# Centring the softmax scores on TensorE, in PSUM, instead of on VectorE

## Chip, cores, metric

One NeuronCore of a Trainium2 chip runs the whole program. The metric is the device time of one execution in microseconds (us), the median of several runs.

## The reference

The input x is 2048 tokens by 128 features, fp32. The block is a pre-LayerNorm transformer block:

```
x = x + attention(layernorm(x))      # 16 heads of 8 features, causal window of 32 tokens
x = x + ffn(layernorm(x))            # 128 -> 512 -> 128, gelu

scores = einsum(q, k) / sqrt(8);  masked where j > i or i - j >= 32
attn   = softmax(scores)           # exp(scores - max) / sum
out    = attn @ v @ Wo + bo
```

W1 and W2 of the ffn each get an update first, scale times products of the normalised rows of tokens 1 to 16.

## The kernel before

**Tiling.** The sequence is cut in 8 chunks of 256 tokens. A chunk is 8 blocks of 32 queries, and 2 blocks make a *unit*, so there are 4 units in a chunk and 32 in all. A unit's scores fill one PSUM bank: 128 partitions (4 heads of a group by 32 queries) by 512 columns (2 blocks, 4 head groups, 64 keys: the block and the one before it). The matmuls of the scores run on bf16 parts of q and k, stacked so that one matmul of 128 rows adds products of several parts and the mask (-1e30) with them; each of the 8 results in a bank takes two such matmuls of 64 columns (L453).

**The life of a unit.** TensorE `scores` (16 matmuls, L453, into `bank_s[s % 2]`); VectorE `row_max` (L808: the negated maximum over each 64 keys, 8 numbers a partition); VectorE `subtract_max` (L815: bank plus negated maximum, into the SBUF tile `centred`); ScalarE `softmax_exp` (L666: exp of `centred` with the scale 1/sqrt(8), into `probs`); VectorE `turn_probs` (L824: a transpose in 32x32 blocks into `probsT`); TensorE `values` (32 fp32 matmuls, L474, into `bank_o`). Two units make a tile of 128 tokens, which VectorE normalises (L833, L838), TensorE transposes (`turn_att`, L516) and multiplies by Wo (`out_proj`, L520), and VectorE adds to x (L846).

**The order.** Each engine has its own instruction queue, in order, written out by hand as a function `step(turn, s)`: s counts the 8 units of a turn (two chunks), and the 4 turns run as turn 0, a loop of two, and the last turn. Step s of TensorE issues: `values` of unit s-3, `out_proj` or `turn_att`, every fourth step `turn_x` (L411) or `project` (q and k of a chunk two ahead, L417 and L418), then `scores` of unit s+1, then every fourth step `project_v` (L423). Step s of VectorE: `row_max(s)`, statistics of a finished tile or `denominators`, `subtract_max(s)`, in every fourth step `split_rest` (L789, L792), `turn_probs(s-2)`, `residual`, `normalise`, and in every fourth step `repeat_high` (L797 to L802). Step s of ScalarE: every fourth step `copy_xT`, then `softmax_exp(s-1)`, `copy_attT`, and in its steps `high`, `middle` and `spread_v` (16 small copies a chunk that lay V out for the matmuls, L649, recorded as L610). GpSimd makes the third bf16 parts and some of the LayerNorm; SyncE moves the bf16 parts through DRAM and back, stacked.

**The waits around the change.** There are two score banks, so `scores` of unit k has to wait until unit k-2 has left its bank: before, that is `centred_done`, VectorE's subtraction. `softmax_exp` waits for `centred_done` of its own unit. After the last turn TensorE goes on with the feed-forward part (L497 and L593), which does not touch the changed code.

Of the kernel before, what the change touches and what calls it, by code (L numbers as in the profile page):

```python
# [20 lines left out]
ACT = mybir.ActivationFunctionType  # L21
F32 = mybir.dt.float32
BF16 = mybir.dt.bfloat16
# [3 lines left out]
P = 128  # L27
# [3 lines left out]
NG = HEADS // GH  # L31
WIN = 32
# [4 lines left out]
UB = BLOCKS // UNITS  # L37
# [13 lines left out]
def block_kernel(nc, x, Wq, bq, Wk, bk, Wv, bv, Wo, bo, W1, b1, W2, b2, scale, out):  # L51
# [4 lines left out]
    SU = 2 * UNITS  # L56
# [5 lines left out]
    with ExitStack() as ctx:  # L62
        def sb(name, shape, dt=F32):
            return ctx.enter_context(nc.sbuf_tensor(name, shape, dt))

        def two(name, shape, dt=F32):
            return [sb(f"{name}{i}", shape, dt) for i in range(2)]

        def bank(name):
            return ctx.enter_context(nc.psum_tensor(name, [P, 512], F32))  # L70

        def sem(name):
            return ctx.enter_context(nc.semaphore(name))
# [17 lines left out]
        ident_bf = sb("ident_bf", [P, P], BF16)  # L91
# [21 lines left out]
        KS = two("KS", [P, 2, NG, KW], BF16)  # L113
        V = two("V", [P, BLOCKS + 1, NG, VC])
        negmax = two("negmax", [P, UB * NG])
        centred = two("centred", [P, UB * NG * 2 * WIN])
        probs = two("probs", [P, UB * NG * 2 * WIN])
        probsT = two("probsT", [P, UB, NG, 2, WIN])
        rden = sb("rden", [P, NG, GH])
# [14 lines left out]
        bank_s = [bank("bank_s0"), bank("bank_s1")]  # L134
# [21 lines left out]
        q_in, k_in = ([sem(f"{n}_in{i}") for i in range(2)] for n in "qk")  # L156
        stacked = [sem("stacked0"), sem("stacked1")]
        v_done, v_set, x_bo_done = sem("v_done"), sem("v_set"), sem("x_bo_done")
        s_ps, max_done, centred_done, probs_done, probsT_done, pv_ps = (
            sem(n) for n in ("s_ps", "max_done", "centred_done", "probs_done", "probsT_done", "pv_ps"))  # L160
        rden_done, att_done, attT_ps, attT_done, wo_ps, x1_done, st2_done, mv2_done = (
            sem(n) for n in ("rden_done", "att_done", "attT_ps", "attT_done", "wo_ps", "x1_done", "st2_done", "mv2_done"))
        var2_done, rstd2_done, xn2_done, x2T_ps, x2T_done = (
# [10 lines left out]
        def ge(eng, s, value):  # L174

            if not isinstance(value, int) or value > 0:
                eng.wait_ge(s, value)

        def by_query(bank_):

            return bank_[:, 0:CHUNK].rearrange("p (n q) -> p q n", q=WIN)

        def turns(eng, body):

            body(0)
            with eng.Fori(1, SUPER - 1) as turn:
                body(turn)
            body(SUPER - 1)
# [207 lines left out]
        def _(pe):  # L396
# [45 lines left out]
            def scores(turn, s):  # L442
                k, b, u = SU * turn + s, s // UNITS, s % UNITS
                if u == 0:
                    pe.wait_ge(stacked[b], STACKS * turn + STACKS)
                ge(pe, centred_done, k - 1)
                for i in range(UB):
                    j = UB * u + i
                    for g in range(NG):
                        dst = bank_s[s % 2][:, (i * NG + g) * 2 * WIN:(i * NG + g + 1) * 2 * WIN]  # L450

                        for o in range(2):
                            mm = nc.tensor.matmul(dst, QS[b][:, o, g].rearrange("p h t -> p (h t)")[:, j::BLOCKS],  # L453
                                                  KS[b][:, o, g, j * WIN:(j + 2) * WIN],
                                                  start=(o == 0), stop=(o == 1))
                mm.then_inc(s_ps, 1)

            def values(turn, s):
                k, b, u = SU * turn + s, s // UNITS, s % UNITS
# [62 lines left out]
            def step(turn, s, last):  # L522

                b, u = s // UNITS, s % UNITS
                first = isinstance(turn, int) and turn == 0
                p1 = projects(turn, b)
                tiles = SU // 2
                if not (first and s < 3) and s < SU + 3:
                    values(turn if s >= 3 else turn - 1, (s - 3) % SU)
                if s % 2 == 1 and not (first and s < 7):  # L530
                    out_proj(tiles * turn + (s - 7) // 2)
                if s % 2 == 0 and not (first and s < 6) and s < SU + 5:
                    turn_att(tiles * turn + (s - 6) // 2, (s - 6) // 2 % 2)
                if s < SU:
                    c = 2 * turn + b
                    if p1 and u == 0:
                        turn_x(c + 2, b)
                if s < SU and p1 and u == 1:
                    project(c + 2, b)
                if s + 1 < SU:  # L540
                    scores(turn, s + 1)
                elif s + 1 == SU and not last:
                    scores(turn + 1, 0)
                if s < SU:
                    if not (last and b == 1) and u == 2:
                        project_v(c + 1, 1 - b)

                if last and s == 2:
                    turn_x2(0)
                    even_tokens()  # L550
                if last and s == 5:
                    weight_update()
                if last and s in (7, 8, 9, 10):
                    up(0, s - 7)
                if last and s == 7:
                    turn_x2(1)
                if last and s in (11, 12):
                    up(1, s - 11)
# [49 lines left out]
        def _(act):  # L608
# [52 lines left out]

            def softmax_exp(turn, s):
                k = SU * turn + s
                act.wait_ge(centred_done, k + 1)
                ge(act, probsT_done, k - 1)
                nc.scalar.activation(probs[s % 2][:], centred[s % 2][:], ACT.Exp,  # L666
                                     scale=float(HD) ** -0.5).then_inc(probs_done, 1)

            def copy_attT(tile):
# [83 lines left out]
        def _(dve):  # L753
# [51 lines left out]
            def row_max(turn, s):  # L805
                k = SU * turn + s
                dve.wait_ge(s_ps, k + 1)
                nc.vector.tensor_reduce(negmax[s % 2][:], bank_s[s % 2][:].rearrange("p (a k) -> p a k", k=2 * WIN),  # L808
                                        AX.X, ALU.max, negate=True).then_inc(max_done, 1)

            def subtract_max(turn, s):
                k = SU * turn + s
                dve.wait_ge(max_done, k + 1)
                ge(dve, probs_done, k - 1)
                nc.vector.tensor_tensor(centred[s % 2][:].rearrange("p (a k) -> p a k", k=2 * WIN),  # L815
                                        bank_s[s % 2][:].rearrange("p (a k) -> p a k", k=2 * WIN),
                                        negmax[s % 2][:].unsqueeze(2).to_broadcast([P, UB * NG, 2 * WIN]),
                                        ALU.add).then_inc(centred_done, 1)

            def turn_probs(turn, s):  # L820
                k = SU * turn + s
# [85 lines left out]
            def step(turn, s, last):  # L907
                b, u = s // UNITS, s % UNITS
                first = isinstance(turn, int) and turn == 0
                p1 = projects(turn, b)  # L910
                tiles = SU // 2
                tile = tiles * turn + s // 2 - 4
                rows = s % 2 == 0 and not first
                out_tile = tiles * turn + (s - 5) // 2
                outs = s % 2 == 1 and not (first and s < 5) and s < SU + 4
                if rows:
                    dve.wait_ge(x1_done, tile + 1)
                if s < SU:
                    row_max(turn, s)
                if rows:  # L920
                    nc.vector.bn_stats(stats2[:, tile] if isinstance(tile, int) else stats2[:, bass.ds(tile, 1)],
                                       x1[:, tile]).then_inc(st2_done, 1)
                if outs:
                    denominators(out_tile, (s - 5) // 2 % 2)
                if s < SU:
                    subtract_max(turn, s)
                if s < SU and p1 and u == 2:
                    split_rest(2 * turn + b + 2, b)
                if not (first and s < 2) and s < SU + 2:
                    turn_probs(turn if s >= 2 else turn - 1, (s - 2) % SU)  # L930
                if s % 2 == 1 and not (first and s < 7):
                    residual(tiles * turn + (s - 7) // 2)
                if outs:
                    normalise(out_tile, (s - 5) // 2 % 2)
                if last and s in (0, 3):
                    ln2_var(s // 3)
                if last and s == 1:
                    ln2_norm(0)
                if last and s == 2:
                    copy_x2T(0)  # L940
                if last and s == 6:
                    update_weights()
                if last and s == 9:
                    copy_x2T(1)
                    ln2_var(2)
                if s < SU and p1 and u == 2:
                    repeat_high(2 * turn + b + 2, b)
# [47 lines left out]
```

## Time and profile before

| | |
|---|---|
| median of 3 runs | 155.36 us (155.30 to 155.66) |
| the profiled execution's own time | 155.66 us |
| its span, first to last instruction | 153.9 us |
| TensorE matmul busy | 131.9 us, 86% |
| VectorE busy | 109.1 us, 71% |
| ScalarE busy | 89.6 us, 58% |
| GpSimd busy | 51.5 us, 33% |

The time is 1.8 us more than the span: what lies around the instructions. TensorE's matmuls and weight loads are recorded apart and overlap. A matmul row's duration holds its latency, so that rows of a pipelined group overlap; what one more of them costs is read from the pitch of a group, not from the row's mean.

Read by stage: up to some 23 us the inputs, constants and the first chunks are prepared; from 23 to 39 us the pipeline of units fills; from 39 to 99 us it runs in a pattern that repeats every 12.1 us (one chunk, four units); then come a last chunk without projections, and from 118 us mostly the feed-forward part.

### The profile page before, as it was taken

The numbers are of one execution on the slowest core, as the hardware profiler recorded it, in microseconds if no ns is written. First come the engines' busy times: TensorE is split into PE (matmuls) and PEld (weight loads), VectorE is DVE, ScalarE is ACT, GpSimd is POOL, SyncE is SP. The second block draws the span as 40 slices with busy tenths as digits, with TensorE's granted clock in tenths as the row PEclk, the third lists the DMA queues.
The fourth block names the chain that finished last, engine by engine and source line by source line (L and its number), as shares of the span: only waits on it lengthen the run. The fifth ranks groups of instructions, "written<-read, shape, count | busy, mean of one in ns | idle before, by whom it ended". The sixth has DMA issues, their size and how long they took to land.

```text
span 153.9 us, 4925 instructions
## 1 busy us (share of the span) xinstructions
PE 131.9 (86%) x1859; PEld 112.1 (73%) x1859; DVE 109.1 (71%) x281; ACT 89.6 (58%) x256; POOL 51.5 (33%) x78
## 2 busy tenths in 40 slices
PE   0747087599999999998999998999899999999992
PEld 0415067499988888888888888999867557777792
DVE  6587959916799699699699879999988544111021
ACT  3337329976387677767767768739922755152500
POOL 6288838960051042023015003501900088500000
PEclk9999999857999999999999999999999999999999
DMA  1794897978217919817746935850000000020222
GB/s 48 194 270 152 267 279 259 232 284 209 68 48 260 239 43 326 213 51 277 190 114 255 222 103 200 240 144 4 0 4 0 6 0 0 4 68 7 62 60 76
DMA packets 27311, 21.08 MB, mean 137 GB/s; under 512 B 1303, under 2 KB 23070, under 8 KB 27294
## 3 DMA queue, kind: packets, MB, share of 16 engines
q1 hardware_dynamic: 27294, 20.85, 45.0%
q8 instruction: 11, 0.18, 0.5%
q14 instruction: 6, 0.05, 0.1%
HBM read 10.88 MB, written 9.96 MB: 135 GB/s over the span
## 4 chain that ended last, share of the span: by engine, by line
PE 53%; DVE 20%; ACT 10%; issue 9%; SPq 2%; DMA 2%; POOL 1%; DVEq 1%; ACTq 0%
PE bank_o L474 14%; PE bank_s L453 8%; PE bank_qk L593 5%; PE bank_s L497 4%; ACT V L610 4%; PE bank_qk L417 4%; PE bank_v L593 3%; DVE negmax L808 3%; PE bank_o L497 3%; DVE probsT L824 3%; PE bank_qk L418 3%; DVE k_parts L802 3%; DVE rest L789 2%; DVE rest L792 2%; DVE q_parts L797 2%
## 5 line engine op out<-in xcount | busy, mean ns | idle before, releaser
L474 PE MATMUL bank_o<-V,probsT 128*32 128x36 f32 x1024 | 37.3, 203 | 4.1 <-DVE probsT L824 3.9
L474 PEld LDWEIGHTS bank_o<-V,probsT 128*32 128x32 f32 x1024 | 33.8, 115 | 9.0 <-issue 5.7
L453 PEld LDWEIGHTS bank_s<-KS,QS 128*128 128x128 bf16 x512 | 35.8, 165 | 1.8 <-DVE centred L815 1.2
L453 PE MATMUL bank_s<-KS,QS 128*128 128x64 bf16 x512 | 35.5, 224 | 1.0 <-DVE centred L815 1.0
L808 DVE TENSOR_REDUCE negmax<-bank_s 128x8 f32<-128x512 f32 x32 | 21.9, 685 | 12.1 <-PE bank_s L453 12.1
L610 ACT ACTIVATE V<-bank_v 32x64 f32<-32x64 f32 x128 | 27.5, 214 | 1.5
L666 ACT ACTIVATE probs<-centred 128x512 f32<-128x512 f32 x32 | 20.0, 627 | 4.7 <-DVE probsT L824 4.3
L824 DVE STREAM_TRANSPOSE probsT<-probs 128x512 f32<-128x512 f32 x32 | 22.4, 701 | 0.2 <-issue 0.2
L280 POOL TENSOR_TENSOR q_parts<-rest,q_parts 128x256 bf16<-128x256 f32 x8 | 6.0, 747 | 49.2 <-ACT q_parts L610 49.2
L815 DVE TENSOR_TENSOR centred<-bank_s,negmax 128x512 f32<-128x512 f32 x32 | 21.3, 664 | 0.2
L610 ACT ACTIVATE attT<-bank_w,bias_cols 128x128 f32<-128x128 f32 x16 | 5.9, 370 | 15.2 <-PE bank_w L516 15.2
L367 POOL TENSOR_TENSOR rstd<-var,half 128x4 f32<-128x4 f32 x4 | 4.1, 1021 | 23.6 <-DVE var L855 23.6
L411 PE MATMUL bank_t<-ident,xn 128*128 128x128 f32 x16 | 4.1, 344 | 7.1 <-DVE xn L782 7.1
L610 ACT ACTIVATE q_parts<-bank_qk,bias_cols 128x256 bf16<-128x256 f32 x8 | 3.8, 474 | 10.8 <-PE bank_qk L418 10.8
L739 ACT ACTIVATE hidden<-bank_o,bias_cols 128x512 f32<-128x512 f32 x6 | 4.0, 686 | 8.7 <-PE bank_o L497 8.5
L417 PE MATMUL bank_qk<-xT,wq 128*128 128x256 f32 x16 | 7.2, 537 | 1.7 <-ACT xT L610 1.5
L411 PEld LDWEIGHTS bank_t<-ident,xn 128*128 128x128 f32 x16 | 2.1, 170 | 8.7 <-DVE xn L782 8.6
L265 POOL TENSOR_TENSOR rstd<-var,half 128x2 f32<-128x2 f32 (+2 forms) x4 | 6.0, 1493 | 6.2 <-DVE var L776 6.2
L964 DVE TENSOR_TENSOR y<-bank_qk,x_bo 128x512 f32<-128x512 f32 x2 | 1.4, 692 | 9.3 <-PE bank_qk L593 6.3
L423 PE MATMUL bank_v<-wv,xT 128*128 128x128 f32 x32 | 6.4, 332 | 1.6 <-ACT V L610 1.6
L593 PEld LDWEIGHTS bank_qk<-w2T,hidden 128*128 128x128 f32 x64 | 7.4, 192 | 0.5 <-issue 0.5
L497 PE MATMUL bank_s<-x2T,w1T 128*128 128x512 f32 x16 | 7.7, 593 | 0.0
(105 smaller groups left out, 215.8 us busy)
## 6 DMA issues: line engine op xcount, KB each, us to landing
k_scr<-k_parts SPq DMA_DIRECT2D x8, 576.0 KB, 4.3
KS<-k_scr SPq DMA_DIRECT2D x8, 576.0 KB, 4.6
q_scr<-q_parts SPq DMA_DIRECT2D x8, 512.0 KB, 3.3
QS<-q_scr SPq DMA_DIRECT2D x32, 128.0 KB, 3.0
x_sb<-in_L_attn_x_dram SPq DMA_DIRECT2D x1, 768.0 KB, 5.3
out_dram<-y SPq DMA_DIRECT2D x3, 256.0 KB, 2.3
w<-in_L_ffn_W_dram SPq DMA_DIRECT2D x2, 256.0 KB, 5.4
x_sb<-in_L_attn_x_dram SPq DMA_DIRECT2D x2, 128.0 KB, 2.4
```

The lines of the kernel that those rows point to most:

```text
L411: mm = nc.tensor.transpose(bank_t[:, t * P:(t + 1) * P], xn[b][:, t], ident[:])
L417: nc.tensor.matmul(bank_qk[:, 0:CHUNK], wq[:], xT[b][:], start=True, stop=True)
L423: mm = nc.tensor.matmul(bank_v[:, t * D:(t + 1) * D], xT[b][:, t * P:(t + 1) * P], wv[:], start=True, stop=True)
L453: mm = nc.tensor.matmul(dst, QS[b][:, o, g].rearrange("p h t -> p (h t)")[:, j::BLOCKS], KS[b][:, o, g, j * WIN:(j + 2) * WIN], start=(o = ...
L474: mm = nc.tensor.matmul(o[q * WIN:(q + 1) * WIN, g * VC:(g + 1) * VC], probsT[s % 2][:, i, g, w, :], V[b][:, j + w, g, :], start=(w == 0), ...
L497: nc.tensor.matmul(bank_h(f, c)[:], w1T[:, c * P:(c + 1) * P], x2T[f % 2][:], start=True, stop=True).then_inc(h_ps, 1)
L593: mm = nc.tensor.matmul(bank_y[:, t * D:(t + 1) * D], hidden[f % 2][:, c, t * P:(t + 1) * P], w2T[:, c], start=(c == 0), stop=(c == HC - 1))
L610: return nc.scalar.activation(dst, src, ACT.Identity, **kw)
L666: nc.scalar.activation(probs[s % 2][:], centred[s % 2][:], ACT.Exp, scale=float(HD) ** -0.5).then_inc(probs_done, 1)
L808: nc.vector.tensor_reduce(negmax[s % 2][:], bank_s[s % 2][:].rearrange("p (a k) -> p a k", k=2 * WIN), AX.X, ALU.max, negate=True).then_in ...
L815: nc.vector.tensor_tensor(centred[s % 2][:].rearrange("p (a k) -> p a k", k=2 * WIN), bank_s[s % 2][:].rearrange("p (a k) -> p a k", k=2 * ...
L824: nc.vector.transpose(probsT[s % 2][:].rearrange("p i g w q -> p (i g w q)"), probs[s % 2][:]).then_inc(probsT_done, 1)
```

## The change

`subtract_max` and the tile `centred` go. VectorE still takes the negated maximum in fp32, and then writes the part of it that its upper 16 bits don't hold as bf16 (`split_max`: `negmax_low` = `negmax` - upper half of `negmax`; 8 numbers a partition). TensorE adds both parts onto the scores in their bank (`centre`): two matmuls, each with the bf16 identity as weights and 512 moving columns, which are the 8 numbers, each repeated 64 times by a stride of zero; the first reads the upper halves of the fp32 words in place, with a step of 4 bytes. ScalarE's exponential reads the bank instead of an SBUF tile. So that the sums can be added to, only the first of the 16 score matmuls of a unit opens the bank.

In TensorE's queue `centre` of unit s-1 stands first in step s, ahead of `values` of unit s-3. `scores` of unit k now waits for the exponential of unit k-2 (`probs_done`) instead of VectorE's subtraction.

```
         def scores:
-                ge(pe, centred_done, k - 1)
+                ge(pe, probs_done, k - 1)
...
-                                                  start=(o == 0), stop=(o == 1))
+                                                  start=(i == 0 and g == 0 and o == 0), stop=False,
+                                                  skip_group_check=True)
                 mm.then_inc(s_ps, 1)
+
+            def centre(turn, s):
+
+                k = SU * turn + s
+                pe.wait_ge(max_parts, k + 1)
+                for part, last in ((high_half(negmax[s % 2]), False), (negmax_low[s % 2][:], True)):
+                    mm = nc.tensor.matmul(bank_s[s % 2][:].rearrange("p (a k) -> p a k", k=2 * WIN), ident_bf[:],
+                                          part.unsqueeze(2).to_broadcast([P, UB * NG, 2 * WIN]),
+                                          start=False, stop=last, skip_group_check=True)
+                mm.then_inc(centred_ps, 1)
...
         TensorE's step:
+                if not (first and s < 1) and s < SU + 1:
+                    centre(turn if s >= 1 else turn - 1, (s - 1) % SU)
                 if not (first and s < 3) and s < SU + 3:
                     values(turn if s >= 3 else turn - 1, (s - 3) % SU)
...
         ScalarE:
-                act.wait_ge(centred_done, k + 1)
+                act.wait_ge(centred_ps, k + 1)
                 ge(act, probsT_done, k - 1)
-                nc.scalar.activation(probs[s % 2][:], centred[s % 2][:], ACT.Exp,
+                nc.scalar.activation(probs[s % 2][:], bank_s[s % 2][:], ACT.Exp,
...
         VectorE:
                 dve.wait_ge(s_ps, k + 1)
+                ge(dve, centred_ps, k - 1)
                 (row_max as before)
-            def subtract_max(turn, s):
-                k = SU * turn + s
-                dve.wait_ge(max_done, k + 1)
-                ge(dve, probs_done, k - 1)
-                nc.vector.tensor_tensor(centred[s % 2][:].rearrange("p (a k) -> p a k", k=2 * WIN),
-                                        bank_s[s % 2][:].rearrange("p (a k) -> p a k", k=2 * WIN),
-                                        negmax[s % 2][:].unsqueeze(2).to_broadcast([P, UB * NG, 2 * WIN]),
-                                        ALU.add).then_inc(centred_done, 1)
+            def split_max(turn, s):
+
+                dve.wait_ge(max_done, SU * turn + s + 1)
+                nc.vector.tensor_tensor(negmax_low[s % 2][:], negmax[s % 2][:], high_half(negmax[s % 2]),
+                                        ALU.subtract).then_inc(max_parts, 1)
```

`split_max` stands in VectorE's step where `subtract_max` stood. `high_half(t)` is the bf16 view of an fp32 tile's upper halves, `t[:].bitcast(BF16)[:, 1::2]`.

## Rows read from the trace of the kernel before

**Rows 1.** The page: chain that ended last, shares by engine.
```profile
PE 53%; DVE 20%; ACT 10%; issue 9%; SPq 2%; DMA 2%; POOL 1%; DVEq 1%; ACTq 0%
```

**Rows 2.** By stretch: length, busy of PE, PEld, DVE, ACT, POOL, clock, DMA share, GB/s.
```profile
63.00:75.15 12.15, 11.34 (x208) 10.46 (x208) 10.75 (x26) 8.84 (x29) 2.61 (x4) 1.00 0.56 180
75.15:87.20 12.05, 11.34 (x208) 10.47 (x208) 10.51 (x26) 8.82 (x29) 2.60 (x4) 1.00 0.67 199
...
99.20:109.00 9.80, 9.14 (x175) 8.62 (x172) 9.71 (x29) 6.70 (x24) 3.13 (x3) 1.00 0.28 71
109.00:118.00 9.00, 8.95 (x142) 7.04 (x143) 7.98 (x19) 4.03 (x13) 2.42 (x3) 1.00 0.01 2
```

**Rows 3.** Waits from 38.9 to 99.2 us: total, times, longest.
```profile
PE bank_o L474 <- DVE probsT L824: 3.3, 10, 0.4
...
PEld bank_qk L417 <- ACT xT L610: 1.2, 4, 0.3
```

**Rows 4.** The chain in order of time: start, us, what.
```profile
75.85 0.43 PE bank_qk L418 x2
76.28 0.95 PE bank_s L453 x16
77.23 1.06 PE bank_o L474 x32
...
98.78 0.42 PE bank_w L520 x2
...
101.20 0.26 PE bank_w L516
...
125.03 0.22 PE bank_w L520 x2
...
127.30 1.72 PE bank_s L497 x4
```

**Rows 5.** Groups of instructions, shapes apart: busy, mean ns, idle before.
```profile
L808 DVE TENSOR_REDUCE negmax<-bank_s 128x8 f32<-128x512 f32 x32 | 21.9, 685 | 12.1 <-PE bank_s L453 12.1
L815 DVE TENSOR_TENSOR centred<-bank_s,negmax 128x512 f32<-128x512 f32 x32 | 21.3, 664 | 0.2
L666 ACT ACTIVATE probs<-centred 128x512 f32<-128x512 f32 x32 | 20.0, 627 | 4.7 <-DVE probsT L824 4.3 <-DVE centred L815 0.2
...
L497 PE MATMUL bank_s<-x2T,w1T 128*128 128x512 f32 x16 | 7.7, 593 | 0.0
...
L593 PE MATMUL bank_v<-w2T,hidden 128*128 128x128 f32 x48 | 5.7, 275 | 0.0
...
L739 ACT ACTIVATE hidden<-bank_s,bias_cols 128x512 f32<-128x512 f32 x8 | 5.4, 687 | 1.2 <-PE bank_s L497 1.2
...
L833 DVE RECIPROCAL rden<-bank_o 128x16 f32<-128x16 f32 x16 | 3.9, 247 | 0.8 <-PE bank_o L474 0.6
...
L855 DVE TENSOR_SCALAR var<-mv 128x4 f32<-128x4 f32 x4 | 0.7, 170 | 0.1
```

**Rows 6.** TensorE's groups from 3.6 to 9 us, shapes apart.
```profile
L418 PE MATMUL bank_qk<-xT,wk 128*128 128x256 f32 x2 | 1.1, 634 | 0.0
...
L437 PE MATMUL bank_o<-band,select 64*128 64x256 bf16 x2 | 0.7, 369 | 0.0
```

**Rows 7.** The timeline while the pipeline fills.
```profile
26.28 0.64 ACT L666 ACTIVATE probs<-centred 128x512 f32<-128x512 f32 x1 [0.19 <-DVE centred L815]
26.30 1.17 PE L453 MATMUL bank_s<-KS,QS 128*128 128x64 bf16 x16 [0.84 <-DVE centred L815]
...
28.57 1.82 ACT L610 ACTIVATE V<-bank_v 32x64 f32<-32x64 f32 x8
30.44 1.23 PE L423 MATMUL bank_v<-wv,xT 128*128 128x128 f32 x4 [1.64 <-ACT V L610]
31.59 1.91 PE L474 MATMUL bank_o<-V,probsT 128*32 128x36 f32 x32
```

**Rows 8.** Busy time of one stretch, columns as in rows 2.
```profile
30.44:36.40 5.96, 5.96 (x85) 5.52 (x85) 2.74 (x5) 5.00 (x19) 3.02 (x2) 0.50 0.74 263
```

More of the change, by code:

```diff
@@ L115, in block_kernel @@
         negmax = two("negmax", [P, UB * NG])
-        centred = two("centred", [P, UB * NG * 2 * WIN])
+        negmax_low = two("negmax_low", [P, UB * NG], BF16)
         probs = two("probs", [P, UB * NG * 2 * WIN])
@@ L158, in block_kernel @@
         v_done, v_set, x_bo_done = sem("v_done"), sem("v_set"), sem("x_bo_done")
-        s_ps, max_done, centred_done, probs_done, probsT_done, pv_ps = (
-            sem(n) for n in ("s_ps", "max_done", "centred_done", "probs_done", "probsT_done", "pv_ps"))
+        s_ps, max_done, max_parts, centred_ps, probs_done, probsT_done, pv_ps = (
+            sem(n) for n in ("s_ps", "max_done", "max_parts", "centred_ps", "probs_done", "probsT_done",
+                             "pv_ps"))
         rden_done, att_done, attT_ps, attT_done, wo_ps, x1_done, st2_done, mv2_done = (
@@ L181, in by_query, with high_half @@
             return bank_[:, 0:CHUNK].rearrange("p (n q) -> p q n", q=WIN)
+        def high_half(t):
+            return t[:].bitcast(BF16)[:, 1::2]
         def turns(eng, body):
@@ L925, in step @@
                 if s < SU:
-                    subtract_max(turn, s)
+                    split_max(turn, s)
                 if s < SU and p1 and u == 2:
```

## The prediction

> **What bounds the kernel now.** I read first the chain that ended last: over half of it is TensorE's [rows 1]. Then, as shares over the span mix stages, busy time by stretch. In the repeating pattern (39 to 99 us, five periods of four units) TensorE is busy 11.34 us of 12.15 and of 12.05, VectorE 10.5 to 10.75, ScalarE 8.8 [rows 2]. TensorE is the bound, and VectorE is what makes it wait now and then: its ten waits on the transpose sum to 3.3 us over the five periods, and four of its weight loads wait 1.2 us on ScalarE's xT [rows 3]. Between such waits its groups follow one another without a gap: in order of time, the chain has project, scores and values, each starting where the last ended [rows 4]. So per period TensorE idles 12.10 - 11.34 = 0.76 us, and no relief of another engine can give more than that. In the last chunk VectorE is the full one (9.71 of 9.80 us), but TensorE idles only 0.66 there; from 109 us TensorE is full again (8.95 of 9.00) [rows 2]. Before 39 us the pipeline fills, and TensorE does wait for others, ScalarE and VectorE both [rows 7, 8].
>
> **VectorE's part.** 32 subtractions of 664 ns go [rows 5]. For each comes an operation on 8 numbers a partition. None of that shape with two inputs is in the trace; the nearest are 170 ns (4 numbers) and 247 ns (16 numbers) [rows 5]. I take 0.2 us, ends 0.17 and 0.25. VectorE sheds 4 x (0.66 - 0.2) = 1.8 us a period, and falls from 10.6 to 8.8 busy. Its worth is the stalls that it ends, at most the 0.76 us.
>
> **TensorE's part: 64 matmuls of 512 bf16 columns.** The trace has no such matmul at full clock. Bounds for one:
> - Above: two fp32 matmuls of 512 columns, four instructions, took 1.72 us: 0.43 each [rows 4].
> - Below: of 256 columns, fp32 took 634 ns and bf16 369 ns in the same early stretch [rows 6]. An estimate from these needs the fixed latency in a row: 275 ns at 128 and 593 at 512 fp32 columns [rows 5] leave 169 ns at none. Off both, bf16 has (369 - 169)/(634 - 169) = 0.43 of fp32's price per column, and 512 columns cost 0.43 x 0.43 = 0.19 us.
> - I take 0.215, half of fp32's, near the lower end, since the bf16 row stands there.
>
> A centring is two of these, 0.43, and the first load of the identity. The second load hides behind the first matmul, and that of the next group behind the second. The first comes behind short score matmuls: a pair of load and matmul takes 0.95/16 = 0.06 us there [rows 4], so I add 0.05: 0.48 a unit. More is possible: behind a `values` group two 128-column matmuls of out_proj take 0.42 us, and later, between long matmuls, 0.22 [rows 4]; a change of group can cost 0.2 us. Ends of a centring: 0.38 and 0.63. The price of fp32 columns (0.9 us) is a rival below.
>
> One rule bears on this price. The Trainium skill, TensorE: Matmul & The Clock Gate, section Back-to-back issue gap, gives 216 ns for an isolated 512-column gap at full clock, and 131 ns per matmul sustained with weight loads pipelined. The first would make a centring 0.43 us and the sum stays as it is; the second would make it 0.26 us and speaks for a smaller loss. The fp32 passes here, back to back with their loads, show no such discount: 0.43 us each, every time [rows 4].
>
> **Where it lies.** TensorE's queue is in order and full, so each centring is path. Per period 4 x 0.48 = 1.92 us come in. The idle 0.76 goes: `values` waited for transposes that queue behind the subtractions, and VectorE now has 13.3 us for 8.8 us of work; `project` waited for xT behind ScalarE's V copies, and these have time too. What is late next is nothing else: net +1.16 a period, five times +5.8.
>
> **The waits added.** Centring of unit s-1 waits for `split_max`, and behind it in TensorE's queue stand `values`, `out_proj` or `turn_att`, and `scores`. The scores of s-1 are finished a whole step (3 us) before; row_max (0.69 [rows 5]), tile statistics and `split_max` end 1.2 to 1.5 us after them, so it waits for nothing in the pattern. `scores` of s+1 now waits for the exponential of s-1: its result latency (0.1 to 0.2) and 0.63 [rows 5], some 0.85 us behind the centring, while `values` (1.05) and `turn_att` (0.26) or more stand between [rows 4]: 0.45 us spare if ScalarE is free. The exponential itself reads PSUM now. With an SBUF source it takes 627 ns; a function with a PSUM source takes 687 [rows 5]; the bound on the other side is a saving of as much. I take nothing: at +-0.06 us it lies within the spare time. VectorE's new wait before row_max is met by order, since scores of s came after the centring of s-2. SyncE's and GpSimd's queues get nothing; DMA loads wait on TensorE's scores, a period ahead.
>
> **The fill (to 39 us).** Scores of unit 2 started at 26.30, when the subtraction was done; the exponential ran to 26.92 [rows 7]. After: `split_max` at 25.7, centring to 26.3, exponential at the same time as now, but scores 2 wait to its end: +0.65. The second exponential waits for centring 1, which stands behind scores 2: 28.6 for 28.0, and so ScalarE's V copies (28.57, 1.82 us) and `project_v` (30.44) move by 0.7 [rows 7]. Centring 2 stands behind `project_v`, and the exponential of unit 2, the next V copies and xT move with it. To the first project of the pattern I count that 0.7, centring 2 at the one clock or the other (0.46 to 0.9) and 0.48 for the fifth: +1.6 to 2.1, I take +1.9. The clock makes this uncertain. TensorE idled 1.64 us before 30.44 [rows 7], and from there to 36.40 the granted clock was 0.50, of its two levels the 1.2 GHz one [rows 8]; the `values` there took 1.91 us for 1.06 later [rows 4, 7]. After the change the idle time is cut up by centrings. If the fall stays out, some 1.5 us come back: +0.4; if it lasts longer, +2.6.
>
> **The last chunk and after.** Seven centrings are left after 99.2 us: 3.36. The idle 0.66 + 0.05 [rows 2] goes: +2.65. The feed-forward part is as before.
>
> **Sum.** 1.9 + 5.8 + 2.65 = 10.35 us on the profiled execution: a span of 164.3, a time of 166.0 beside its own 155.66. That execution was 0.3 above the median of 155.36, so the forecast is 165.7. Low end of the terms: centring 0.38, fill +0.4: 5 x (1.52 - 0.76) + 2.66 - 0.71 + 0.4 = 6.2, so 161.5. High end: centring 0.63, fill +2.6: 5 x (2.52 - 0.76) + 4.41 - 0.71 + 2.6 = 15.1, so 170.5.
>
> **Rivals.**
> - *The bank ring closes through ScalarE.* `scores` waits for an exponential that queues behind V copies (1.82 us at a stretch [rows 7]) or `middle`. For it: such waits show in the fill, and both score banks are now held longer, by centring and exponential. Against: ScalarE is busy 8.8 us of a period that becomes 13.3 [rows 2]. It decides where an exponential starts over 0.45 us after its centring; at two waits of 0.4 us a period, and as much at the end, +5: 170.5.
> - *A centring costs like fp32,* 2 x 0.43 and the load, 0.9 us, through the repeated columns or the 4-byte step of the upper halves. For it: nothing here reads so. Against: a repeated band is what the 369 ns row reads [rows 6]. 5 x (3.6 - 0.76) + 6.3 - 0.71 + 3 = 22.8: 178.
> - *Centrings hide in TensorE.* Below 0.38 us each, in loads and matmuls that overlap more than I think; at 0.26: 5 x (1.04 - 0.76) + 1.82 - 0.71 + 1 = 3.5: 159. Rows 4 speak against it.
> - *VectorE was the bound (faster).* TensorE's rows would be stretched by waiting, its true work far under 11.34 us a period. VectorE's shed 1.8 us would then set the pace: it decides where TensorE's work plus 1.92 is under 12.1, so under 10.2. At 9.5 the period is 11.4: 5 x -0.7, the last chunk -0.9, the fill +1.0: 152. Against: scores take 0.95 and `values` 1.05 to 1.06 in the pattern, wherever they follow on, waited for or not [rows 4].
> - *The change doesn't do what it says* would need the old subtraction to stay; it is gone from VectorE's list.
>
> **Chances.** Forecast with its terms 0.70, ring 0.11, fp32 price 0.05, hidden centrings 0.09, VectorE bound 0.05. The range of the time is 160.5 to 171: the forecast's ends, the ring's price, and part of the hidden case; under 2 in 10 is left out. About 0.3% is what a measurement of this kernel can tell from no change. Faster 0.04 (most of the VectorE bound), within 0.3% 0.02 (the tails of the last two cases), slower 0.94.
>
> **What the profile after would show.** The page: 64 more matmuls on TensorE, a VectorE some 15 us less busy, a negmax_low row of 0.17 to 0.25. Pattern: a period of 13.3 us with TensorE idle under 0.2 and no waits on the transpose; in the chain of waits, pieces of two centring matmuls of 0.43 to 0.5. The ring would show as TensorE's score loads waiting on ScalarE's probs in the pattern. The fill: score matmuls waiting on probs, V copies 0.7 later. I am wrong if the period is under 12.5 or over 14, or if TensorE still idles 0.7 in it.

## The result and the profile after

The changed kernel takes 164.82 us (median of 4 runs, 164.21 to 165.49), the kernel before 155.51 in the runs beside it: a ratio of 1.0599, 95% interval 1.054 to 1.0658. It is slower by 9.3 us. Forecast were 165.7, in a range of 160.5 to 171.

The page after, its busy times and the chain by engine (before: [rows 1] and the table above them). TensorE's share of the chain went from 53% to 80%, VectorE's from 20% to 5%: one queue now sets nearly every step.

```profile
span 162.8 us, 5053 instructions
PE 145.1 (89%) x1923; PEld 113.8 (70%) x1923; DVE 99.5 (61%) x281; ACT 89.3 (55%) x256; POOL 51.0 (31%) x78
...
PE 80%; ACT 7%; DVE 5%; issue 2%; SPq 2%; DMA 1%; POOL 1%; DVEq 0%
```

The new and the changed instructions, by form (busy, mean ns, idle before). They answer to the subtraction and the exponential of [rows 5]. A centring matmul's mean of 395 ns holds its latency; its pitch is in the next view.

```profile
L684 ACT ACTIVATE probs<-bank_s 128x512 f32<-128x512 f32 x32 | 19.1, 598 | 22.4 <-PE bank_s L469 22.3
...
L469 PE MATMUL bank_s<-negmax,ident_bf 128*128 128x512 bf16 x32 | 12.6, 395 | 0.1
L469 PE MATMUL bank_s<-negmax_low,ident_bf 128*128 128x512 bf16 x32 | 12.6, 395 | 0.0
L833 DVE TENSOR_TENSOR negmax_low<-negmax 128x8 bf16<-128x8 f32 x32 | 11.3, 352 | 0.2
```

Part of one period in the chain of waits (start, us, what). Two projections, scores, a centring (0.43 us for its two matmuls), values: every piece starts where the last one ended, and no other engine stands between. Against [rows 4] the groups have kept their pitch, 0.95 and 1.05 us.

```profile
66.40 0.43 PE bank_qk L422 x2
66.83 0.43 PE bank_qk L423 x2
67.27 0.95 PE bank_s L458 x16
68.22 0.43 PE bank_s L469 x2
68.65 1.05 PE bank_o L490 x32
69.71 0.26 PE bank_w L532
69.97 0.94 PE bank_s L458 x16
70.91 0.53 PE bank_v L428 x4
```

Busy time by stretch (length; TensorE's matmuls, its loads, VectorE, ScalarE, GpSimd; clock, DMA). Periods of 12.70 us with TensorE busy in all of them, against 12.15 with 11.34 in [rows 2]; VectorE fell from 10.6 to 9.0.

```profile
54.12:66.83 12.71, 12.71 (x218) 10.67 (x217) 8.81 (x26) 8.83 (x28) 2.56 (x4) 1.00 0.63 186
66.83:79.53 12.70, 12.70 (x218) 10.66 (x217) 9.03 (x27) 8.83 (x28) 2.53 (x4) 1.00 0.65 193
```

TensorE's waits on compute engines over the whole span (total, times, longest). The waits on the transpose, 3.3 us in the pattern alone before [rows 3], are down to 0.8 in all; in their place stand waits of the scores on the exponential.

```profile
PEld bank_s L458 <- ACT probs L684: 3.9, 5, 1.2
...
PE bank_s L458 <- ACT probs L684: 2.2, 3, 0.8
...
PEld bank_o L490 <- DVE probsT L840: 0.8, 2, 0.4
```

None of the waits on the exponential lies in the pattern (40.8 to 98 us): two are in the fill, three in the last chunk.

**Where the 8.9 us of span lie.** Four marks in the chain cut every kernel's span: the start of the first projection of the pattern, that of the fifth, four periods later, and the first feed-forward matmul (before: L417, L417, L497). I call the stretches fill, loop, tail and rest. The table has the later runs too.

| kernel | fill | loop | tail | rest | span |
|---|---|---|---|---|---|
| before | 38.87 | 48.36 | 29.81 | 36.9 | 153.9 |
| changed | 40.80 | 51.01 | 33.73 | 37.3 | 162.8 |
| e5: before, scores wait for the exponential | 38.55 | 48.97 | 31.50 | 36.8 | 155.8 |
| e2: before, zeros added by two matmuls | 38.61 | 50.76 | 31.89 | 36.8 | 158.1 |
| e11: both | 38.47 | 50.76 | 33.54 | 36.8 | 159.6 |

The change cost 1.9 us in the fill, 2.65 in the loop, 3.9 in the tail, and 0.4 behind it, where the last centring stands after the first feed-forward matmul.

Not all fills can be set side by side. From 28 to 37 us the mean granted clock was 0.62 in the kernel before, in the changed kernel and in e5, with a stretch at 0.50 in each; in e2 and e11 it was 1.00. Loop and tail ran at 1.00 in all five.

### The profile page after: what moved, and what is told of

Read it like the earlier page. It is cut to its first block, busy times and chain, and to the rows that moved or that the text cites. A ratio compares the mean times of both kernels' runs of the same rounds, so it can differ in the third digit from the quotient of the medians.

```text
span 162.8 us, 5053 instructions
## 1 busy us (share of the span) xinstructions
PE 145.1 (89%) x1923; PEld 113.8 (70%) x1923; DVE 99.5 (61%) x281; ACT 89.3 (55%) x256; POOL 51.0 (31%) x78
## 4 chain that ended last, share of the span: by engine, by line
PE 80%; ACT 7%; DVE 5%; issue 2%; SPq 2%; DMA 1%; POOL 1%; DVEq 0%
PE bank_o L490 20%; PE bank_s L458 16%; PE bank_s L469 9%; PE bank_qk L611 4%; PE bank_s L513 4%; PE bank_w L536 3%; PE bank_v L611 3%; PE bank_o L513 3%; PE bank_qk L422 3%; ACT V L628 3%; PE bank_v L428 3%; PE bank_w L532 2%; PE bank_qk L423 2%; PE bank_t L416 2%; DMA x_sb<-in_L_attn_x_dram 1%
## 5 line engine op out<-in xcount | busy, mean ns | idle before, releaser
L490 PEld LDWEIGHTS bank_o<-V,probsT 128*32 128x32 f32 x1024 | 33.1, 114 | 15.1 <-issue 14.2
L490 PE MATMUL bank_o<-V,probsT 128*32 128x36 f32 x1024 | 36.8, 201 | 0.0
L684 ACT ACTIVATE probs<-bank_s 128x512 f32<-128x512 f32 x32 | 19.1, 598 | 22.4 <-PE bank_s L469 22.3
L469 PE MATMUL bank_s<-negmax,ident_bf 128*128 128x512 bf16 x32 | 12.6, 395 | 0.1
L469 PE MATMUL bank_s<-negmax_low,ident_bf 128*128 128x512 bf16 x32 | 12.6, 395 | 0.0
L628 ACT ACTIVATE attT<-bank_w,bias_cols 128x128 f32<-128x128 f32 x16 | 5.9, 369 | 11.4 <-PE bank_w L532 11.4
L833 DVE TENSOR_TENSOR negmax_low<-negmax 128x8 bf16<-128x8 f32 x32 | 11.3, 352 | 0.2
L862 DVE TENSOR_TENSOR x<-bank_w,x_bo 128x128 f32<-128x128 f32 (+1 forms) x16 | 4.6, 286 | 9.1 <-PE bank_w L536 9.0
L422 PE MATMUL bank_qk<-xT,wq 128*128 128x256 f32 x16 | 6.7, 512 | 1.2 <-ACT xT L628 1.2
```

What stands on the lines that cost most here:

```text
L422: nc.tensor.matmul(bank_qk[:, 0:CHUNK], wq[:], xT[b][:], start=True, stop=True)
L469: mm = nc.tensor.matmul(bank_s[s % 2][:].rearrange("p (a k) -> p a k", k=2 * WIN), ident_bf[:], part.unsqueeze(2).to_broadcast([P, UB * NG ...
L490: mm = nc.tensor.matmul(o[q * WIN:(q + 1) * WIN, g * VC:(g + 1) * VC], probsT[s % 2][:, i, g, w, :], V[b][:, j + w, g, :], start=(w == 0), ...
L628: return nc.scalar.activation(dst, src, ACT.Identity, **kw)
L684: nc.scalar.activation(probs[s % 2][:], bank_s[s % 2][:], ACT.Exp, scale=float(HD) ** -0.5).then_inc(probs_done, 1)
L833: nc.vector.tensor_tensor(negmax_low[s % 2][:], negmax[s % 2][:], high_half(negmax[s % 2]), ALU.subtract).then_inc(max_parts, 1)
```

## The experiments

After the result my theory was: TensorE's queue is the path and a centring costs 0.43 us of it; VectorE's relief ended idle time and restarts. The rivals: the longer bank ring (scores wait for the exponential) carries much of the loss; or the place of the centring in TensorE's queue does.

**e1, no centring.** VectorE's part and the new wait, without TensorE's part.

```
-                if not (first and s < 1) and s < SU + 1:
-                    centre(turn if s >= 1 else turn - 1, (s - 1) % SU)
...
-                act.wait_ge(centred_ps, k + 1)
+                act.wait_ge(max_parts, k + 1)
```

> The changed kernel without its 64 centring matmuls (the subtraction of the maximum is left out; the exponential waits for split_max). VectorE's relief and the new wait of scores on the exponential stay, TensorE's added work goes. Theory (each centring is 0.43 us of TensorE's path, and VectorE's relief ends restarts worth 1.16 us a period, not the 0.76 of idle time): period 12.70 - 1.73 = 10.97 us, time 164.8 - 32 x 0.43 = 151.0, between 150 and 152. Rival 1 (relief is worth only the idle 0.76): period 11.34, time 152.5 to 153. Rival 2 (much of the loss is the bank ring through ScalarE, not the matmuls): over 153.5, with score loads waiting on probs in the pattern.

Measured: 153.49 us, ratio 0.9892 (0.9858 to 0.9926). The period came to 11.5 us, not 10.97:

```profile
61.62:73.09 11.47, 11.31 (x209) 10.47 (x209) 9.16 (x26) 8.71 (x29) 2.60 (x4) 1.00 0.66 203
73.09:84.52 11.43, 11.31 (x208) 10.48 (x208) 9.05 (x26) 8.71 (x29) 2.60 (x4) 1.00 0.66 194
```

VectorE's relief alone is worth 0.6 us a period. The waits on the transpose are gone, but with a shorter period `project` still waits for xT behind ScalarE's V copies (the chain's piece is 0.70 us as before, 0.43 in the changed kernel). My 10.97 wrongly took every restart as ended. In the tail nothing was won (30.5 us for 29.8): scores waited for exponentials there, as rival 2 had it, though it put them in the pattern. These waits are over half of what TensorE's loads waited for the exponential over e1's span (4.0 us). The rows from 95 to 120 us (total, times, longest):

```profile
PEld bank_s L458 <- ACT probs L682: 2.4, 2, 1.7
PE bank_s L458 <- ACT probs L682: 2.0, 2, 1.5
```

**e2, TensorE's part alone.**

```
+                for last in (False, True):
+                    mm = nc.tensor.matmul(bank_s[s % 2][:].rearrange("p (a k) -> p a k", k=2 * WIN), ident_bf[:],
+                                          zero8[:].unsqueeze(2).to_broadcast([P, UB * NG, 2 * WIN]),
+                                          start=False, stop=last, skip_group_check=True)
                 mm.then_inc(s_ps, 1)
```

> The kernel before, VectorE's subtraction and all, with two 512-column bf16 matmuls of zeros added onto each unit's scores at their end: TensorE's part alone. Theory (TensorE's queue has 10.94 us of own work a period, 12.67 with the zeros, and the waits on VectorE would have vanished behind it in any case): period 12.7 to 13.0, time 163 to 166, the same as the changed kernel within 1%. Rival (the waits on the transpose stay, so the relief of VectorE gave back 1.16 us a period): period 13.8, time 155.5 + 32 x 0.43 = 169.3.

Measured: 159.73 us, ratio 1.0283 (1.0247 to 1.032), below both. The loop is as the theory had it, a period of 12.64 with TensorE busy throughout and VectorE at its old 10.6:

```profile
51.46:64.08 12.62, 12.62 (x217) 10.74 (x217) 10.62 (x26) 8.90 (x29) 2.60 (x4) 1.00 0.51 158
64.08:76.72 12.64, 12.64 (x218) 10.76 (x217) 10.68 (x26) 8.74 (x29) 2.60 (x4) 1.00 0.72 207
```

So VectorE's relief gives nothing back in the changed kernel's pattern: behind 1.7 us more of TensorE's work the waits vanish with or without it. What the theory had wrong is the rest. The same matmuls cost 2.1 us in the tail, where the changed kernel pays 3.9. In the fill e2 is at 38.61 us for 38.87, but at a clock of 1.00 for 0.62, so that this does not show what the matmuls cost there. Loop and tail of e2 carry 4.5 us of the changed kernel's 8.9; the rest comes from how the centring is tied in, and from what the matmuls themselves cost in the fill.

**e3, one matmul of the two.**

```
-                for part, last in ((high_half(negmax[s % 2]), False), (negmax_low[s % 2][:], True)):
+                for part, last in ((high_half(negmax[s % 2]), True),):
```

> The changed kernel with the first centring matmul only (the low part of the maximum is not added). Theory (TensorE's queue is the path and a matmul of 512 bf16 columns costs 0.215 us of it): 164.8 - 32 x 0.215 = 157.9, period 11.84. Rival 1 (a change of group or the wait costs more than the columns, so that the second matmul is not half the price): under 0.15 us each, 160 or more. Rival 2 (the ring through ScalarE sets the last chunk): half of its 1.2 us of waits goes as well, 157.3.

Measured: 158.92 us, ratio 1.0263 (1.0224 to 1.0303): 1 us above the theory. In the chain the one matmul is 0.22 us, half of the pair, which rules rival 1 out for the queue itself:

```profile
67.58 0.53 PE bank_v L428 x4
68.11 0.22 PE bank_s L469
68.32 1.05 PE bank_o L490 x32
```

The period fell to 12.0, not 11.84, because shortening it uncovered the wait on xT again: `project`'s first piece was 0.55 to 0.62 us.

**e4, one maximum per partition.** Neither engine does the centring; ScalarE's bias does.

```
-        centred = two("centred", [P, UB * NG * 2 * WIN])
+        shift_by = two("shift_by", [P, 1])
...
-                ge(pe, centred_done, k - 1)
+                ge(pe, probs_done, k - 1)
...
+                nc.scalar.activation(probs[s % 2][:], bank_s[s % 2][:], ACT.Exp, bias=shift_by[s % 2][:],
...
         row_max: negmax is [P, 1], over bank_s[s % 2][:]
         subtract_max:
+                nc.vector.tensor_scalar(shift_by[s % 2][:], negmax[s % 2][:], float(HD) ** -0.5, None,
+                                        ALU.mult).then_inc(centred_done, 1)
```

> The kernel before, but one maximum per partition over all 512 columns instead of eight (a softmax is the same for any shift that is the same for its keys), scaled by an operation on one number a partition and given to the exponential as its bias; ScalarE reads the bank, scores wait for the exponential. Neither VectorE's subtraction nor TensorE's centring. Theory: as e1, TensorE bound with a period of 10.97, time 150 to 152, if the bias costs ScalarE under 0.1 us a unit. Rival (the exponential with a bias from PSUM takes 0.69 instead of 0.60 and closes the bank ring): 153 to 155.

Measured: 153.59 us, ratio 0.9888 (0.9832 to 0.9944). Fill and loop gained, 37.63 us and periods of 11.4, but the tail went from 29.8 to 32.3. Scores waited there for exponentials that stood behind V copies and token pairs in ScalarE's queue. These are rows of e4's timeline (start, us):

```profile
103.70 1.81 ACT L610 ACTIVATE V<-bank_v 32x64 f32<-32x64 f32 x8
105.54 1.14 ACT L610 ACTIVATE pair<-bank_qk,pick 128x128 f32<-128x128 f32 x4
106.56 1.28 ACT L666 ACTIVATE probs<-bank_s,shift_by 128x512 f32<-128x512 f32 x2
...
107.32 1.15 PE L453 MATMUL bank_s<-KS,QS 128*128 128x64 bf16 x16 [1.62 <-ACT probs L666]
```

The wait is not all of it. Behind it the granted clock in e4's profile was 0.50 from 109 to 112 us, and TensorE's groups took longer in the chain, here a half of `weight_update`, first before and then in e4:

```profile
112.46 0.86 PE bank_qk L510 x2
```

```profile
109.89 1.71 PE bank_qk L510 x2
```

With the groups on either side (1.42 us for 0.94, 1.35 for 1.05) that makes 1.6 of the tail's 2.5 us.

**e5, the ring alone,** and **e11, ring and zeros.**

```
-                ge(pe, centred_done, k - 1)
+                ge(pe, probs_done, k - 1)
```

> The kernel before with one wait changed: scores of unit k wait for the exponential of k-2, not for VectorE's subtraction. The ring alone, with no centring matmul. The zeros of e2 cost 4.8 us and the changed kernel 9.3, so 4.5 us come from how the change is tied in, 2.2 of them in the fill and 1.8 in the tail. Theory A (the longer bank ring is most of it): 157 to 158.5. Theory B (what costs is that a centring waits its turn in TensorE's queue, so that the exponential and all of ScalarE's work behind it come late; the ring alone adds little where the exponential is early): 155.0 to 156.5, the fill's first project at 38.9 to 39.3 as before, at most 1 us in the tail, where exponentials queue behind V copies.

> The kernel before with both: the zeros of e2 (+4.8 us) and the wait on the exponential of e5 (+2.2). If the causes add: 161.5 to 162.3, and what is left to the changed kernel's 164.8 is the place of the centring in the queue. If TensorE's longer period hides the ring: 160, and the place in the queue is nearly all of the rest.

Measured: e5 157.08 us, ratio 1.0116 (1.0069 to 1.0164); e11 161.22, ratio 1.0382 (1.0359 to 1.0405). e5 fell at theory A's lower edge. Its place speaks against A in the fill (38.55 us for 38.87, at the same mean clock of 0.62) and for it in the tail (31.50 for 29.81). One wait in the loop, 0.8 us, was on a load of KS. e11 lies between its two expectations: on e2 the ring adds 1% more, all of it in the tail (33.54 for 31.89 us). e11's tail is the changed kernel's in size, 33.54 against 33.73. The spans differ by 3.2 us: 2.3 of it in the fill, where e11 ran at the full clock and the changed kernel did not (e6 and e10 below put this at 1.0), 0.25 in the loop, 0.2 in the tail, and the rest by the one late centring.

**e6, the same centring earlier in TensorE's queue.**

```
                 elif s + 1 == SU and not last:
                     scores(turn + 1, 0)
+                if s < SU:
+                    centre(turn, s)
                 if s < SU:
                     if not (last and b == 1) and u == 2:
                         project_v(c + 1, 1 - b)
```

> The changed kernel with the centring of unit s moved up in TensorE's queue: behind the scores of s+1 and ahead of project_v, weight_update and turn_x2, where it stood behind them and first in the next step. Same work. Theory B (its place in the queue makes ScalarE late in the fill, where it stands behind project_v): exponential of unit 2 1.3 us or more earlier, first project at 39.3 to 39.8 for 40.80, time 162 to 163.3. Theory A (ring): 164 to 165, no change.

Measured: 163.24 us, ratio 1.0535 (1.0491 to 1.0578), inside theory B's band, though the interval touches that of the changed kernel. The fill took 39.40 us for 40.80. Most of that is the clock and not the order. e10 below has e6's program up to the last turn, and its fill took 40.40; the rows of the two differ in the granted clock, 1.00 in e6 and 0.50 in e10:

```profile
28.00:34.00 6.00, 4.72 (x72) 3.50 (x71) 4.31 (x6) 4.91 (x19) 5.41 (x6) 1.00 0.95 280
```

and e10:

```profile
28.00:34.00 6.00, 5.31 (x49) 3.48 (x48) 3.81 (x6) 4.01 (x15) 5.40 (x6) 0.50 0.92 283
```

So the clock is worth 1.0 us of this fill, and the earlier centring 0.4 (40.40 for 40.80). The order does show in the distance from the first exponential to the third. It is 4.1 us before (26.28 to 30.41) and 6.9 in the changed kernel (26.28 to 33.16), 4.8 in e6, and 5.5 in e10 at the slow clock; but in e6 and e10 the first exponential starts 0.8 us later, at 27.05. In the changed kernel the third exponential (the row at 33.16) waits for a centring that stands behind `project_v`, and that behind V copies; ScalarE is idle for 2.16 us:

```profile
31.05 1.22 PE L428 MATMUL bank_v<-wv,xT 128*128 128x128 f32 x4 [0.65 <-ACT V L628]
...
32.06 0.63 PE L469 MATMUL bank_s<-negmax,ident_bf 128*128 128x512 bf16 x1
...
33.16 0.60 ACT L684 ACTIVATE probs<-bank_s 128x512 f32<-128x512 f32 x1 [2.16 <-PE bank_s L469]
```

In e6 the exponential follows the V copies at once:

```profile
29.96 1.82 ACT L628 ACTIVATE V<-bank_v 32x64 f32<-32x64 f32 x8
31.81 0.60 ACT L684 ACTIVATE probs<-bank_s 128x512 f32<-128x512 f32 x1
```

In e10, at 0.50, it waits 0.29 us:

```profile
32.52 0.60 ACT L684 ACTIVATE probs<-bank_s 128x512 f32<-128x512 f32 x1 [0.29 <-PE bank_s L469]
```

**e7, V copies one step later, in every turn,** on the changed kernel; **e8,** the same on e4.

```
-                    if not (first and b == 0) and u == 0:
-                        spread_v(turn, b, 1)
...
                     if p1 and u == 1:
                         high(turn + 1, b)
+                    if not (first and b == 0) and u == 1:
+                        spread_v(turn, b, 1)
```

> The changed kernel with ScalarE's second half of V copies (8 copies, 1.82 us) issued one step later, behind that step's exponential instead of ahead of it. Same work. If the waits of scores on the exponential in the last chunk (1.2 us) come from these copies: 163.3 to 163.8. If they come from the centring's place in TensorE's queue: 164.5 to 165.

> The one-maximum kernel of e4 (153.6) with the V copies one step later. In e4 scores wait 2.2 us on exponentials that stand behind V copies and token pairs in the last chunk, and the projections wait for xT behind V copies, 0.3 a period. If both go: 150 to 151.5. If only the xT waits go: 152.3.

Both came out slower, against both expectations: 169.00 us, ratio 1.0895 (1.0832 to 1.0958), and 160.90, ratio 1.0398 (1.0344 to 1.0453). The move brought the ring into the pattern, with periods of 13.8 us in e7. e7's chain shows how:

```profile
69.85 0.36 ACT k_parts L628
...
70.24 0.22 ACT V L628
...
72.08 0.61 ACT probs L684
...
72.73 1.17 PE bank_s L458 x16
73.90 0.53 PE bank_v L428 x4
```

The copies wait behind `high`, which waits for TensorE's projection, and the next step's exponential then stands behind all of them. A ring that costs nothing in the pattern (no wait in the changed kernel) costs 1 us a period after a change of ScalarE's order alone: what spare time it had, it had for that order only. In e8 the granted clock fell in the pattern as well, to a mean of 0.94, so that its time is not the ring's alone.

**e9, e4 with the new order in the last turn only,** and **e10,** the same on e6.

```
-                    if not (first and b == 0) and u == 0:
+                    if not (first and b == 0) and u == 0 and not last:
                         spread_v(turn, b, 1)
...
-                    if last and s == 4:
+                    if last and s == 5:
                         token_pairs(1, pair2)
+                    if last and u == 1:
+                        spread_v(turn, b, 1)
```

> The one-maximum kernel of e4 with ScalarE's order changed in the last turn alone: the 8 V copies and the second token pairs come one step later, behind the exponential, instead of ahead of it. If the tail's 2.5 us over the kernel before (32.3 for 29.8 us from the last loop project to the first feed-forward matmul) are scores that wait for exponentials behind these: tail 30 to 30.5, time 151 to 151.7. If not: 153.6, as e4.

> The changed kernel with the centring moved up (e6, 163.2) and the same order of ScalarE in the last turn as e9. The ring's share of the changed kernel's loss is then gone: tail 32.2 us for 33.9, time 161.3 to 162. If the ring costs nothing there: 163.2.

Measured: e9 151.56 us, ratio 0.9771 (0.9745 to 0.9796), as expected, with a tail of 29.2 us (from 83.52 to 112.70) for e4's 32.3, of which 1.6 was the clock. It is the fastest kernel of the study, 3.6 us under the kernel before. It asks more of the data: a partition's eight rows share one shift, and a row whose own maximum lies far enough under the largest of them would lose its sum to underflow. That follows from the arithmetic; no run here has such data. e10 gave 163.00, ratio 1.0504 (1.0477 to 1.0532), not the 161.3 to 162: its tail is 33.3 us for e6's 33.9. The waits of scores on the exponential are gone from it, as expected. But `weight_update` (L524), which also waits for the V copies, now finds them late (waits from 96 to 127 us: total, times, longest):

```profile
PE bank_v L524 <- ACT V L628: 0.8, 1, 0.8
```

Without these 0.8 us the tail would be 32.5, near the 32.2 that was expected (an estimate from these rows). So the ring's share of the tail is borne out. e9 has the same wait, 0.9 us, and is fast in spite of it. The two tails ran at a clock of 1.00 and can be set side by side; the spans can't, for the clock in the fill.

**e12, split_max with one SBUF input.**

```
+                nc.vector.scalar_tensor_tensor(negmax_low[s % 2][:], bank_s[s % 2][:, 0:UB * NG], 0.0,
+                                               negmax[s % 2][:], ALU.mult, ALU.add)
```

> The changed kernel, but split_max takes its first input from the score bank (times zero, plus the negated maximum), so that it reads one SBUF tensor, not two, while GpSimd works; the low part is then wrong. If its rows of 0.5 to 2.2 us come from two SBUF inputs beside GpSimd's instructions, the longest is now under 0.3 us. If any VectorE instruction is held up by GpSimd there, they stay. No change of the time in either case, as no centring waits for it.

One run: 164.09 us. The rows of the two kernels' `split_max` (duration ns min/median/max), first the changed kernel:

```profile
L833 DVE TENSOR_TENSOR negmax_low<-negmax x32: 119/152/2186, 25.4 to 124.4; 128x8 bf16<-128x8 f32 x32
```

and e12:

```profile
L833 DVE SCALAR_TENSOR_TENSOR negmax_low<-bank_s,negmax x32: 118/148/167, 25.8 to 124.0; 128x8 bf16<-128x8 f32 x32
```

## Why the prediction was right, and where it was not

The forecast stands on the right bound (TensorE's in-order queue was full), and the time came within 0.9 us of it. The terms miss by more, in both directions.

- **Centring, 0.48 us.** It took 0.43, at 0.215 a matmul as chosen. The 0.05 for the first load was not paid: the load hides. Columns repeated by a stride of zero, read with the 4-byte step or without it, cost 0.215 each, half of the 0.43 of an fp32 instruction. So the rival of the fp32 price (0.9) is out, and so is the one of hidden centrings (0.26). The lower bound of 0.19 had a flaw: its 634 and 369 ns are from an early stretch where matmuls took longer (an instruction of L418 has 634 ns there and 379 in the pattern), and the latency of 169 ns taken off them is from late rows. Of the two figures of the Trainium skill, TensorE: Matmul & The Clock Gate, section Back-to-back issue gap, the gap of 216 ns agrees with this; the 131 ns of a sustained stream was not seen, with centring matmuls 0.215 us apart.
- **A period, +1.16 us.** Failed in size: +0.6 (12.10 to 12.70), and 3.2 us over the five periods instead of 5.8. The mis-sized term is what the stalls were worth. I read 0.76 us as idle, from the busy share. But every restart of TensorE has latency that the view counts as busy: `project` took 0.70 in the chain after its wait and 0.43 now, `values` 1.12 and 1.05. With 1.73 put in and 0.6 coming out, 1.1 went. So the idle 0.76 was no upper bound of what can go, though VectorE's relief by itself (e1) took only 0.65.
- **VectorE's relief as what ends the stalls.** Wrong as a cause: e2 has the same period without it. TensorE's own longer period ends them.
- **The fill, +1.9.** 1.93 by the profile, but the agreement is in part luck. The working starts from the wait on the exponential (+0.65), and at a like clock that wait alone moves nothing (e5: 38.55 us). Its second half is borne out in direction: exponentials come later and later, because each waits for a centring that has to wait for its turn in TensorE's queue, and behind `project_v` above all. That one place is worth only 0.4 us to the first `project` (e10). How the rest is shared between the centrings' own time and the waits is open, as e2 and e11 had the fast clock there. The slow clock did not stay out. For 30.4 to 37.0 us in the changed kernel the mean was 0.51 against the 0.50 of [rows 8], again after a stretch in which TensorE stood still in parts:

```profile
30.40:37.00 6.60, 5.95 (x60) 4.14 (x61) 4.38 (x7) 3.00 (x14) 2.92 (x2) 0.51 0.75 245
```

- **The last chunk, +2.65.** Failed in size: 3.75 (scores of its second step 5.17 us late, the feed-forward 8.92). The step that failed is the clearance of the new wait. It was worked out for the pattern, with ScalarE free, and taken over into the last chunk. ScalarE is not free in the pattern either. These are rows of the changed kernel (start, us):

```profile
76.53 1.82 ACT L628 ACTIVATE V<-bank_v 32x64 f32<-32x64 f32 x8
...
78.66 0.59 ACT L684 ACTIVATE probs<-bank_s 128x512 f32<-128x512 f32 x1
```

The exponential stands behind eight V copies and ends at 79.25. TensorE's `out_proj` ends at 79.10, and the exponential is in time only because `project` (79.10 to 79.97) stands ahead of the scores. The last chunk has no `project`, and in its second such step token pairs (1.14 us) join the V copies; TensorE waits 0.8 us there. So the rival of the ring, given 0.11 and placed in the pattern too, happened in the last chunk and not in the pattern, at 1.7 us in e5 and at as much on top of e2 in e11.

- **split_max, 0.2 us.** Median 0.152, mean 0.352, for the reason below. Off the path, as said, but for two waits of a centring's load on it, 0.4 us together. The exponential took 598 ns for 627, within its bounds.

That the sum came out near is luck in part, by cancelling: 2.6 us too much in the five periods, 1.1 too little in the last chunk, nothing in the fill.

## What to carry to other kernels

Work moved to the engine whose in-order queue is full costs all of its time there, and the relief on the other engine is worth only waits that the moved work would not have covered anyway. Put the moved work in its old engine's place, without the relief (as e2 does), to see this before building the rest. When a wait is moved to a later producer, or a step of a chain to another queue, look at what stands ahead of it there in every stage, first turn and last turn too; here that cost 1.7 us of 8.9 in the last chunk and a part of the 1.9 in the fill. Idle time read off a busy share can fall short of what a stall costs: the restart behind it is counted as busy. And two profiles can be compared in a stretch only where their granted clocks there are the same; the same program's fill differed by 1.0 us between e6 and e10.

## What the runs showed of the hardware

VectorE's `split_max`, 8 numbers a partition, was stretched from 0.15 to as much as 2.19 us where GpSimd's tensor operations ran beside it. With two SBUF inputs its rows in the fill were these, while GpSimd worked on x_bo from 28.52 to 33.33 us; the longest of them ended at 33.35:

```profile
28.52 4.81 POOL L292 TENSOR_TENSOR x_bo<-x_sb,bo_row 128x512 f32<-128x512 f32 x3
...
28.85 0.96 DVE L833 TENSOR_TENSOR negmax_low<-negmax 128x8 bf16<-128x8 f32 x1
...
31.16 2.19 DVE L833 TENSOR_TENSOR negmax_low<-negmax 128x8 bf16<-128x8 f32 x1
```

With one of the two inputs in PSUM (e12) all 32 stayed at or under 167 ns beside the same GpSimd work. e12 also changes the operation and drops the bf16 input with its 4-byte step, so that the place of the input is the likely cause and not one shown by itself. Other VectorE instructions in this stretch kept their time (a row_max at 30.43 took 0.69 us). The other unexpected number is ScalarE's: the exponential from PSUM took 598 ns without a bias and 684 with one (e9), against 627 from SBUF.
